# The first MoE's prologue reordered: first-batch tiles ahead, shared products begun at once

## The diff under test

- The 16 parts of expert weights are taken in another order: the gate and up part of all eight experts first (0 to 7), then the down parts (8 to 15).
- Loads: the three shared weight blocks are brought ahead of `x2` and `x3`.
- The list of the prologue is written out by hand. The first shared `gu` stands ahead of the first batch's `pick`; further shared steps stand between the routing steps of both batches. Parts 12 to 15 get their low split, and the last lifts, inside the sparse loop (`fill2`, j of 0 and 1).
- GpSimd writes the token number of all rows once, at the start (`tokens`); VectorE's `mark` for the first MoE writes only the weight.
- The table of tiles has one cell more per expert (3 instead of 2): tiles that are full of first-batch rows, then what is left of that batch, then the rest. A fetch of tiles 0 to `WHOLE` - 1 (`WHOLE` is 9) waits for the scatters of groups 0 and 1 alone.
- TensorE's first `hidden` waits for parts 0 to 7, and its first `sink` for the others and the lifts.

```diff
--- before.py
+++ after.py
@@ -20,6 +20,7 @@
 SPARE = NE * ROOM
 CLEAR = 9
 CLEARS = -(-(SPARE // 128 + 1) // CLEAR)
+WHOLE = -(-(T - NE * 127) // 128)
 BATCHES = (((0, 1), (2, 3)), ((0, 1), (2,), (3,)))
 NEG = -1e30
 MARK = -3e38
@@ -101,39 +102,40 @@
     def prefetch(n):
         return [("fetch", n, j) for j in range(NX - 1)]
 
-    parts = [part(0, q) for q in range(16)]
+    parts = [part(0, 2 * x_ + p) for p in range(2) for x_ in range(NE)]
+
+    def part_of(what, *ks):
+        return [(what, 0, (0, 1, 3)[k // 3], k % 3) for k in ks]
+
     yield from [("load", q) for q in ("x0", "x1", "gw", "ident", "iw")]
-    yield from bring(("sh", 0, 0)) + [("load", "x2"), ("load", "upper"), ("load", "row"), ("load", "x3")]
-    yield from bring(("sh", 0, 1), ("sh", 0, 2), *parts)
-    yield ("warm", 40)
+    yield from bring(("sh", 0, 0), ("sh", 0, 1)) + [("load", "row"), ("load", "upper")] + bring(("sh", 0, 2))
+    yield from [("load", "x2"), ("load", "x3")] + bring(*parts)
+    yield from [("warm", 40), ("tokens",)]
     yield from [("stats", "m0", 0, 4, 0), ("stats", "m0", 4, 4, 4), ("rough", "m0", 0, 8, 0), ("moments", "m0", 0, 8, 0)]
-    yield from centre("m0", 1, 4, "dve") + centre("m0", 0, 0, "act") + [("gates",), ("stats", "m0", 8, 4, 8)]
-    yield from [("flip", "m0", 1, 4, 5), ("flip", "m0", 0, 6, 7), ("logits", 0, 1, 1), ("logits", 0, 0, 3)]
-    yield from [("blank", 0), ("stats", "m0", 12, 4, 12), ("unturn", 0, 1, 1), ("unturn", 0, 0, 3)]
-    yield from high(*(("sh", 0, i) for i in range(3)), *parts[0:3]) + [("pick", 0, 0), ("sel", 0, 0), ("shift", 0, 0), ("warm", 12)]
-    yield from [("count", 0, 0, 3), ("place", 0, 0, 3), ("choose", 0, 0)] + marks(0, 0, 1) + spread(0, 0, 0) + spread(0, 1, 0)
-    yield from high(*parts[3:9]) + [("warm", 20), ("rough", "m0", 8, 8, 8), ("moments", "m0", 8, 8, 8)]
-    yield from centre("m0", 3, 12, "dve") + centre("m0", 2, 8, "act")
-    yield from [("flip", "m0", 3, 4, 5), ("flip", "m0", 2, 6, 7), ("logits", 0, 3, 4), ("logits", 0, 2, 5)]
-    yield from [("mark", 0, 0, 1)] + spread(0, 0, 1) + low(*(("sh", 0, i) for i in range(3)))
-    yield from [("unturn", 0, 3, 4), ("unturn", 0, 2, 5), ("pick", 0, 1), ("sel", 0, 1), ("shift", 0, 1), ("gu", 0, 0, 0)]
-    yield from [("mark", 0, 1, 1)] + spread(0, 1, 1) + [("count", 0, 1, 6), ("place", 0, 1, 6), ("choose", 0, 1)]
-    yield from marks(0, 2, 3) + scatters(0, 2, 3)
-
-    def fill1(s, late):
-        if (s, late) == (1, 0):
-            yield ("tables", 0)
-        elif (s, late) == (2, 0):
-            yield from [("zfill", 0), ("offs", 0, 7)]
-        o, p, q = (0, 0, 2, 4, 6, 8, 11, 14, 16, 16, 16, 16, 16)[s:s + 3]
-        if late:
-            yield from low(*parts[p:min(q, 9)]) + split("act", "dve", *parts[max(p, 9):max(q, 9)])
-        else:
-            yield from lifts(*parts[o:p])
-        if (s, late) == (9, 1):
-            yield from prefetch(0)
-
-    yield from shared(0, [0, 1, 3], fill1, 1)
+    yield from high(("sh", 0, 0), ("sh", 0, 1))
+    yield from centre("m0", 1, 4, "dve") + centre("m0", 0, 0, "act") + [("gates",)] + low(("sh", 0, 0), ("sh", 0, 1))
+    yield from [("flip", "m0", 1, 4, 5), ("flip", "m0", 0, 6, 7)] + high(("sh", 0, 2))
+    yield from [("logits", 0, 1, 1), ("logits", 0, 0, 3), ("blank", 0)] + low(("sh", 0, 2))
+    yield from [("unturn", 0, 1, 1), ("unturn", 0, 0, 3)] + high(*parts[0:3])
+
+    yield from part_of("gu", 0) + [("pick", 0, 0), ("sel", 0, 0), ("shift", 0, 0), ("warm", 8), ("count", 0, 0, 4), ("place", 0, 0, 4)]
+    yield from [("choose", 0, 0)] + marks(0, 0, 1) + scatters(0, 0, 1)
+    yield from part_of("gu", 1) + part_of("tm", 0, 1) + part_of("gh", 0, 1) + part_of("gu", 2, 3)
+    yield from [("stats", "m0", 8, 4, 8)] + part_of("gl", 0, 1) + part_of("tm", 2) + part_of("gh", 2) + part_of("gu", 4)
+    yield from [("stats", "m0", 12, 4, 12), ("rough", "m0", 8, 8, 8), ("moments", "m0", 8, 8, 8)]
+    yield from centre("m0", 3, 12, "dve") + centre("m0", 2, 8, "act") + part_of("gl", 2) + part_of("tm", 3)
+    yield from [("flip", "m0", 3, 6, 7), ("flip", "m0", 2, 4, 5)] + part_of("gu", 5)
+    yield from [("logits", 0, 3, 6), ("logits", 0, 2, 7)] + high(*parts[3:8]) + part_of("tm", 4) + low(*parts[0:3])
+    yield from [("unturn", 0, 3, 6), ("unturn", 0, 2, 7), ("pick", 0, 1), ("sel", 0, 1), ("shift", 0, 1)]
+    yield from part_of("down", 0) + part_of("gh", 3) + part_of("gl", 3) + part_of("down", 1) + part_of("gh", 4) + part_of("gu", 6)
+    yield from [("count", 0, 1, 6), ("place", 0, 1, 6), ("choose", 0, 1)] + marks(0, 2, 3) + scatters(0, 2, 3)
+    yield from part_of("tm", 5) + part_of("gl", 4) + [("tables", 0), ("zfill", 0)] + part_of("down", 2) + part_of("gh", 5)
+    yield from part_of("down", 3) + part_of("gu", 7) + part_of("gl", 5) + high(*parts[8:12]) + low(*parts[3:5])
+    yield from part_of("tm", 6) + part_of("gh", 6) + part_of("down", 4) + [("offs", 0, 7)] + part_of("gu", 8) + part_of("gl", 6)
+    yield from high(*parts[12:14]) + low(*parts[5:7]) + part_of("down", 5) + part_of("tm", 7) + part_of("gh", 7)
+    yield from part_of("gl", 7) + high(*parts[14:16]) + low(*parts[7:9]) + part_of("down", 6) + part_of("tm", 8) + part_of("gh", 8)
+    yield from part_of("gl", 8) + low(*parts[9:11]) + part_of("down", 7) + low(parts[11]) + part_of("down", 8)
+    yield from lifts(*parts[8:12]) + prefetch(0)
 
     def fill2(j):
         names = [("sm", 1)] + [("wqi", k) for k in range(4)]
@@ -143,6 +145,8 @@
                 yield from split("pool", "pool", names[i - 1])
             if i < len(names):
                 yield from bring(names[i])
+        if j < 2:
+            yield from low(*parts[12 + 2 * j:14 + 2 * j]) + lifts(*(parts[12:16] if j else ()))
         if j % 3 == 2 and j < 24:
             yield ("keep", j // 3)
         if j == 27:
@@ -922,9 +926,8 @@
                     regs[m, j] = e.value_load(OFF[0:1, j:j + 1], min_val=0, max_val=max(PLACES[m]))
                     t.wait_ge(*drained(("turn_x", m, j), j % 2))
                     if j == 0 and m == 0:
-                        for x_ in range(16):
-                            t.wait_ge(*lo_of(("ex", 0, x_ // 2, x_ % 2)))
-                        t.wait_ge(S["lifted"], NE)
+                        for x_ in range(NE):
+                            t.wait_ge(*lo_of(("ex", 0, x_, 0)))
                     elif j == 0:
                         for x_ in range(NE):
                             t.wait_ge(S[f"raw{3 + 2 * x_}"], 32)
@@ -949,6 +952,10 @@
                 elif kind == "sink":
                     m, j = a
                     t.wait_ge(*drained(("turn_g", m, j), 4 + j % 2))
+                    if j == 0 and m == 0:
+                        for x_ in range(NE):
+                            t.wait_ge(*lo_of(("ex", 0, x_, 1)))
+                        t.wait_ge(S["lifted"], NE)
                     bank = 6 + j % 2
                     free(bank)
                     H, L = MOE[m].GTH[:, j % 2, :], MOE[m].GTL[:, j % 2, :]
@@ -1420,7 +1427,9 @@
                     ins = tt(MS[:, r, :], ps[:, 0:8 * num].rearrange("p (t e) -> p t e", e=NE), starts, ALU.add)
                     c = then(ins)
                     total = ps[:, 8 * num:8 * num + 8]
-                    ins = e.tensor_scalar(CUT[:, q, :].bitcast(i32), total, 127.0, None, ALU.add)
+                    if m == 0 and q == 0:
+                        then(e.tensor_copy(CUT[:, 0, :].bitcast(i32), total))
+                    ins = e.tensor_scalar(CUT[:, q + 1 - m, :].bitcast(i32), total, 127.0, None, ALU.add)
                     if q + 1 == len(BATCHES[m]):
                         after(then(ins))
                         ins = e.tensor_tensor(CNTR, total[0:1, :], first[0:1, :], ALU.add)
@@ -1438,7 +1447,7 @@
                     e.tensor_copy(XI[:, 1, r], k1[:, r]).then_inc(S["xi"], 1)
                 elif kind == "tables":
                     m = a[0]
-                    nc_ = len(BATCHES[m])
+                    nc_ = 3
                     cut, num, be, ib, bs = (v[:, 0:nc_, :] for v in (CUT.bitcast(i32), NUM, BE, IB, BS))
                     by_cell = lambda v: v.rearrange("p (o e) -> p o e", o=1).to_broadcast([128, nc_, NE])
                     flat = lambda v: v.rearrange("p k e -> p (k e)")
@@ -1511,9 +1520,11 @@
                     t.wait_ge(S["weights"], WEIGHED[m, g])
                     if r:
                         t.wait_ge(S[f"sct{g}"], 128 * m + 64)
-                    c = then(e.tensor_copy(rows[:, :, D], W2[:, r, 4 * g:4 * g + 4]))
-                    after(c)
-                    ts(rows[:, :, D + 1], token[:, 4 * g:4 * g + 4], float(T * r), None, ALU.add).then_inc(S["marked"], 1)
+                    ins = e.tensor_copy(rows[:, :, D], W2[:, r, 4 * g:4 * g + 4])
+                    if m:
+                        after(then(ins))
+                        ins = ts(rows[:, :, D + 1], token[:, 4 * g:4 * g + 4], float(T * r), None, ALU.add)
+                    ins.then_inc(S["marked"], 1)
```

(6 more changed lines are left out.)

## The program it belongs to

```python
def _moe_forward(x, gate_w, w_gate, w_up, w_down, sw_gate, sw_up, sw_down):   # x: 2048 x 256
    scores = jax.nn.softmax(x @ gate_w, axis=-1)                # 8 experts
    topk_w, topk_idx = jax.lax.top_k(scores, 2)
    comb = zeros((T, 8)).at[arange(T)[:, None], topk_idx].add(topk_w)
    g = silu(einsum('td,edh->teh', x, w_gate)) * einsum('td,edh->teh', x, w_up)   # hidden 176
    routed = einsum('teh,ehd,te->td', g, w_down, comb)
    shared = silu(x @ sw_gate) * (x @ sw_up) @ sw_down          # hidden 352
    return routed + shared

x = x + 0.5 * ffn(layernorm(x))
x = x + attention(layernorm(x))      # top 32 keys by the indexer, 16 heads
x = x + 0.5 * ffn(layernorm(x))
```

## Where the time went without the edit

| | |
|---|---|
| median of 3 runs | 945.12 us (939.4 to 948.74) |
| the profiled execution | 942.61 us, span 940.8 us |
| granted TensorE clock, mean | 0.988 |
| PE busy | 881.9 us (94%) |
| DVE busy | 682.2 us (73%) |
| ACT busy | 536.7 us (57%) |
| POOL busy | 433.3 us (46%) |
| chain that ended last | PE 75%, DVE 9%, issue 6%, ACT 4%, POOL 3%, DMA 2% |

### Profiler output for the unedited kernel

One profiled execution on the slowest core, in us unless ns is written; L12 is line 12 of the kernel. 1 busy time (PEld: TensorE's weight loads), 2 busy tenths in 40 slices (PEclk: granted clock), 3 DMA queues, 4 the chain that ended last, 5 costly groups with the idle time before them and its releaser, 6 DMA issues.

```text
span 940.8 us, 19092 instructions
## 1 busy us (share of the span) xinstructions
PE 881.9 (94%) x5847; PEld 784.5 (83%) x5847; DVE 682.2 (73%) x2366; ACT 536.7 (57%) x1564; POOL 433.3 (46%) x569
## 2 busy tenths in 40 slices
PE   7838999988999999999999999999999998999997
PEld 3427889977877789889899988999989997789996
DVE  7737666759889677666678766877778675847786
ACT  4415445435655566766666676666657774525562
POOL 0671268745130265334233334455427776126672
PEclk9979999999999999999999999999999999999999
DMA  9231498474020010000000000898000114624474
GB/s 349 86 130 57 170 318 302 150 139 114 1 56 1 1 36 24 1 2 1 1 1 2 1 1 1 255 316 252 1 1 29 41 54 177 280 69 125 135 241 171
DMA packets 52450, 96.25 MB, mean 102 GB/s; under 512 B 5824, under 2 KB 37184, under 8 KB 50304
## 3 DMA queue, kind: packets, MB, share of 16 engines
q1 hardware_dynamic: 44672, 73.20, 24.0%
q0 software_dynamic: 7680, 21.83, 7.4%
HBM read 44.99 MB, written 50.02 MB: 101 GB/s over the span
## 4 chain that ended last, share of the span: by engine, by line
PE 75%; DVE 9%; issue 6%; ACT 4%; POOL 3%; DMA 2%; DVEq 0%; POOLq 0%; SPq 0%; ACTq 0%
PE ps L788 35%; PE ps L793 32%; PE ps L1037 4%; POOL SP L1808 2%; PE ps L946 2%; PE ps L916 2%; DVE PA L1647 1%; DVE RR L1271 1%; ACT RR L1080 1%; POOL xg L1762 1%; DVE st L1312 1%; PE ps L831 1%; DMA RAW<-yr 1%; DVE xl L1271 1%; DVE PA L1271 1%
## 5 line engine op out<-in xcount | busy, mean ns | idle before, releaser
L1808 POOL TENSOR_SCALAR SP<-SP,RC 128x128 f32<-128x128 f32 (+1 forms) x256 | 192.4, 768 | 246.1 <-DVE RC L1696 245.2
L1271 DVE TENSOR_TENSOR RR<-ps,RR 128x256 fp32r<-128x256 f32 (+2 forms) x322 | 157.8, 525 | 71.6 <-ACT RR L1080 70.4
L793 PE MATMUL ps<-RR,RA 128*128 (+1 forms) x1002 | 178.0, 317 | 9.2 <-issue 4.7
L793 PEld LDWEIGHTS ps<-RR,RA 128*128 128x128 f32 x1002 | 144.4, 190 | 16.2 <-issue 12.9
L1080 ACT ACTIVATE RR<-ps 128x256 fp32r<-128x256 f32 (+2 forms) x322 | 137.1, 469 | 29.2 <-PE ps L788 26.1
L1240 ACT ACTIVATE SP<-SP,NB 128x128 f32<-128x128 f32 (+1 forms) x256 | 113.5, 444 | 67.2 <-DVE NB L1686 66.9
L788 PE MATMUL ps<-xh,RR 128*128 128x512 f32 x368 | 132.8, 404 | 2.1 <-DVE FA L1271 2.1
L1647 DVE SCALAR_TENSOR_TENSOR PA<-R,IW,PA 128x128 f32<-128x128 f32 x240 | 93.3, 451 | 40.9 <-ACT R L1232 40.8
L1776 POOL DMA_INDIRECT yr<-FA,IDX x78 | 84.0, 1077 | 72.8 <-ACT FA L1080 35.5
L793 PE MATMUL ps<-RR 128*128 128x256 f32 x768 | 103.3, 284 | 2.2 <-DVE RR L1271 2.2
L793 PEld LDWEIGHTS ps<-RR 128*128 128x128 f32 x768 | 96.5, 190 | 3.0 <-DVE RR L1271 2.7
(11 more groups left out here) (236 smaller groups left out, 1882.4 us busy)
## 6 DMA issues: line engine op xcount, KB each, us to landing
xg<-stage SPq DMA_DIRECT2D x15, 1161.0 KB
FA<-xg SPq DMA_DIRECT2D x78, 129.0 KB
kept<-RR SPq DMA_DIRECT2D x8, 1216.0 KB
RR<-kept SPq DMA_DIRECT2D x8, 1216.0 KB, 11.4
X<-yr POOLq DMA_DIRECT2D x6, 512.0 KB, 5.6
RAW<-yr SPq DMA_DIRECT2D x6, 512.0 KB, 5.1
RAW<-wex_in SPq DMA_DIRECT2D x8, 352.0 KB, 9.0
RAW<-wsh_in SPq DMA_DIRECT2D x6, 384.0 KB, 7.8
```

The costliest lines, as they stand in the source:

```text
L793: return e.matmul(o, a, c, start=start, stop=stop, skip_group_check=True)
L1271: return e.tensor_tensor(o, p, q, alu)
L1808: ins = e.tensor_scalar(SP[:, k, i, o:o + w], SP[:, k, i, o:o + w], RC[:, k, 2 * i + z:2 * i + z + 1], None, ALU.mult)
```

## A guess before measuring

TensorE was taken to bound the kernel (94% busy), except ahead of the first sparse loop. The terms 11 + 3 - 2 = 12 us, carried to the end, gave 933 us, with 922 to 944 in 8 of 10.

## Timing with the edit

About level: a run takes 0.35% less time than it did.

| | before | after |
|---|---|---|
| median (42 executions each) | 943.62 us (933.18 to 949.51) | 938.06 us (934.11 to 940.92) |
| ratio after / before | | 0.9965, 95% interval 0.9948 to 0.9982 |
| the profiled execution | 942.61 us, span 940.8 us | 935.67 us, span 933.9 us |

The kernel became faster by 0.35%, with an interval from 0.18 to 0.52%; the medians lie 5.6 us apart, the means of all executions 4.2 us. (The ratio leaves out the five executions of the kernel before that are over 1.5% above its fastest.) The forecast was 12 us, and the range held the time. The times of before lie in two clusters, 16 of 42 under 940 us and 26 over 941 us; those of after lie in one. The first trace of before is of its upper cluster.

A forecast was written before the change was run, and what follows sets the result against it.

The forecast's parts named there:

- 11 us for shared work done earlier: Ahead of the congested stretch: three more gate and up products and two downs done, 3 x 2.76 + 2 x 1.42 = 11 us.
- Most of the stalls come back.: Hole before the first sparse loop: zero-block writes and scatters stay, so most such stalls recur; if none did, near 20 us.
- It takes back about 2 us by delaying the second batch's counts.: Prologue at 30 to 40 us: VectorE, 8.35 us busy of ten, loses about 2 us by delaying the second batch's counts.
- Four splits moved into the loop are worth 3 us.: Four weight splits of about 0.75 us each move into the sparse loop, saving 3 us of VectorE ahead of it.
- The early tiles save little now.: First-batch tiles fetched without the second batch's writes save little, but let the loop start when the shared work ends.
- Carried to the end.: After the prologue: the 12 us gain reaches the end because later stages follow one another on TensorE.
- The prediction's rival: Denser VectorE work delays second-batch routing, scatters and zero writes; code and fetches stall in the sparse loop: 950 us; slower, 0.06.

The follow-up runs named there:

- three variants timed on another chip: The kernel after, each with one edit: all four groups awaited again, 943.62 us; moved splits put back ahead of the loop, 939.81 us; idle TensorE products added, 937.45 us.

## Afterwards

### Why the prediction was right in its direction and wrong in its size

**The main cause of what was measured.** The change takes a hole out of the prologue and lengthens the first sparse loop. The hole is a stretch from about 51 to 74 us in the kernel before, in which VectorE, ScalarE and TensorE stood still for up to 13 us at a time while SyncE wrote eight blocks of zeros. Three points in time show both effects: the last shared add (the last residual add of the shared expert ahead of the sparse loop), the sum behind the loop, and the end. In four traces of the kernel before, the last shared add came at 92.09, 93.55, 99.43 and 103.15 us, and the whole took 934.79, 937.19, 942.61 and 946.68 us, in the same order; in two of the kernel after it came at 88.74 and 87.99. So the change brings that point forward by 3 to 15 us, depending on the execution it is compared with. From there to the sum behind the loop it takes 90.68 and 90.02 us instead of 85.06 to 86.17, so 4 to 6 us are given back. Against the quick executions of before nothing is left, against the slow ones 5 to 11 us, and over all the medians differ by 5.6 us (943.62 and 938.06), the ratio is 0.9965.

**The step that failed.** The sum was 11 us for shared work done earlier, 3 us for four weight splits moved into the loop, less 2 us for a later second batch, and all of it carried to the end. The moved splits were no gain of 3 us, since nothing covers them in the loop either; with them, and with a smaller part from TensorE's clock, the way from the last shared add to the sum became 4 to 6 us longer, and that is most of what is missing from the 12 us.

**The cost of one shared task and where the tasks stood.** The prediction took 4.2 us of TensorE for one and expected three more products of gate and up and two more downs ahead of the hole. That count came true: at about 52 us TensorE had done three products of gate and up and no down in the first trace of before, six and two in that of after. The last shared add came 10.7 us sooner in this pair, against 12 forecast. But it came only 3.4 us sooner than in the execution of before with the smallest hole, so it is luck of the pair that the size was nearly met, and three terms behind it were wrong in ways that partly cancelled:

- *"Most of the stalls come back."* This failed for the long ones. In the kernel after the eight zero blocks were issued in 8.90 us instead of 24.09, and no engine waited beside them for 5 us with its operands ready. A shorter stall was left ahead of them: in the second trace of the kernel after TensorE had ended the second batch's logits at 43.97 us, and ScalarE began to copy them at 46.20; in three variants timed on another chip only at about 47.7. With the zero blocks held back in the kernel before, the waits of 9.15 us on VectorE and 12.60 us on TensorE went too (the later one to 3.46 us), and the last shared add came at 88.86 us (the kernel took 943.68 us even so, since its loop then had to wait for the zero blocks). The kernel after writes them 14 us later, after a pause of 12.6 us in the scatters. The Trainium skill's page "DMA: Bandwidth & Descriptors" states, in "Issuing engines are not separate DMA queues", that transfers started by different engines run on the same 16 DMA engines and interleave; by that the zero blocks would be slowed by the scatters beside them. The traces bear it out only in part: the zero blocks of the kernel before did take longer amid scatters (24.09 us, against 9.01 us when they were held back behind them), but the DMA engines were busy only 0.41 of the time at 50 to 60 us, and in the kernel after scatters ran beside most of the zero blocks as well. How the delay comes about stays open.
- *"It takes back about 2 us by delaying the second batch's counts."* This was too small. These counts came 14 us later (first read at 60.40 instead of 46.06 us), because six shared products of gate and up stood ahead of the second batch's logits on TensorE, which began at 43.66 instead of 33.78 us, and ScalarE had five weight copies of 3.49 us in all ahead of the silu that VectorE needed. VectorE waited 9.41 us for it, and TensorE later 5.50 us for VectorE. With that silu put ahead of the copies the last shared add came 2.5 to 3.2 us sooner and the kernel took 934.41 us instead of 937 to 938.
- *"Four splits moved into the loop are worth 3 us."* This failed as a term of the sum. It counted the VectorE time that left the prologue and not its price where it went: from the loop's first product to the first write back it took 9.57 us instead of 6.31, and the first product of the loop's second stage waited 2.17 us for the last lift (a copy of weights by ScalarE). The four splits took 2.57 us there, as they are 512 wide; 0.75 us is what one of 704 takes. With splits and lifts ahead of the loop again the kernel took 939.81 us, and from the last shared add to the sum it was 91.16 us instead of 90.68 and 90.02. So moving them was worth 0.5 to 1.1 us; the rest of its excess stands ahead of the edit.

**"The early tiles save little now."** This failed; the prediction's sum had nothing for them. With every fetch waiting for all four groups again, the changed kernel took 943.62 us, 5.6 us more, and its loop began at 94.53 instead of 88.54 us; some 2 us of this come from a late prologue on that chip, and 4 to 5 us from the fetches. The reorder made the second batch's scatters end at 87.8 us instead of 72.6, so that the loop depended on a relief that the kernel before didn't need.

**"Carried to the end."** Half true. In the pair of first traces all that was left behind the first sparse loop arrived (6.2 us at the sum, 6.9 in the span); inside it 4.5 us of 10.7 went. The larger part is the moved splits and lifts: put back ahead of the loop they held its first product until 5.13 us after the last shared add (1.76 in both kernels), and the way to the sum stayed as long. In the kernel before they were done while the shared tasks still ran. How much each takes is worked out from these rows and not measured alone. A smaller part is TensorE's clock, which was granted at its lower level, 1.2 GHz, from about 97 to 103 us, after a stretch in which TensorE worked only 5.71 us of ten. With idle products in these gaps the granted clock stayed at 2.4 GHz and the loop was 0.8 to 1.5 us shorter, while the whole time was 937.45 us, not to be told apart. The Trainium skill's page "TensorE: Matmul & The Clock Gate" describes this in "HAM oscillation — how this bites in real kernels": after waits for data the next work starts at the low clock. The trace agrees: in the kernel after the expert product behind that second-stage product took 2.12 us for its six matmuls, instead of 1.23 at the full clock.

**The profile taken as the kernel.** The prediction measured its gain from one execution, of 942.61 us, whose hole was of the large kind. The three times of before that stood beside it were 939.4, 945.12 and 948.74 us, so a spread of one per cent was in sight, and the prediction makes nothing of it. By the four traces it is mostly the size of the hole. For the medians this choice matters less, as the median of before, 943.62 us, is itself of the kind with a large hole.

**The opposite side.** The prediction's rival was that late routing would slow the loop, to 950 us. Its mechanism was real (late scatters, a late loop, 943.62 us with every fetch waiting for all scatters), but the early tiles met it.

### What to carry to other kernels

Where the times of a kernel lie in two clusters, take a trace of each before the gain of a change is summed: a wait that varies between executions is worth its mean, not its size in one trace. Work moved out of a full stretch has a price where it lands; here the splits cost nearly the same ahead of the loop and in its first rounds, as neither place covered them. When variants are timed on different chips, compare a point ahead of the edit first: here it lay 2 us apart. When products of a second job are put between the steps of a first one, look on each in-order engine at what now stands ahead of the short step that another engine waits for; here five copies ahead of one silu cost about 3 us.

### What the runs showed of the hardware

When SyncE wrote the zero blocks amid GpSimd's scatters, not only the transfers were slow. These are rows of SyncE's instructions on that line (duration in ns: least, median, most), first in the kernel before, then in the kernel after:

```profile
L1864 SPq MOVE xg<-FA x8: 3/14/1399, 48.1 to 70.9; - x8
```

```profile
L1879 SPq MOVE xg<-FA x8: 13/29/38, 61.9 to 70.4; - x8
```

A register move that needs no transfer took up to 1,399 ns in the one and at most 38 in the other, and the former in the same stretch in which VectorE, ScalarE and TensorE stood with their operands ready. The stretch was longer in some executions than in others of the same program, and it was gone when the zero blocks were written later. What the engines waited for there is not shown by any row. One rival to the zero blocks' traffic as such stands untested, that the engines' own instructions came late: in the first trace of before a packet of 16 KB on an instruction queue began at about 65.0 us and took 1.3 us, and ScalarE went on at 67.31 after its 5.25 us; another began at about 71.0 us and took 0.8, and VectorE went on at 72.36 after 6.99 us. Two other waits of the kind had scatters beside them but no zero block: that of ScalarE at 44 to 46 us in the kernel after, and one of 5.18 us on VectorE, ended at 48.48 us, in the kernel before with its zero blocks held back.
